# A fused attention and FFN kernel: the first chunk's four value tiles interleaved by V blocks, first loads on one queue, inverse roots on GpSimd

### What does this kernel compute?

```python
def ln(x): m = mean(x, -1); v = var(x, -1); return (x - m) / sqrt(v + 1e-5)
# layer 1: attention over 4096 fixed key and value tokens, D = 1024
g = gelu(ln(x) @ K.T)                          # exact gelu
w = g / norm(g, axis=-1) * sqrt(4096)
x = x + ln(w @ V)
# layer 2: FFN on y = ln(x); y_prev is y shifted down by one row within a batch
xr = mu_r * y + (1 - mu_r) * y_prev ; xk = mu_k * y + (1 - mu_k) * y_prev
x = x + ln(sigmoid(xr @ W_r.T) * (relu(xk @ W_k.T) ** 2 @ W_v.T))
```

### Which lines change?

Three things are changed.

- The four x tiles of chunk 0 are loaded in the order in which VectorE takes them, all by SyncE's queue, and none by ScalarE's.
- Chunk 0 has two PSUM tiles `ps_e`, for value tiles 0 and 1, over all the `ps_s` banks and the transposing bank; tiles 2 and 3 have `ps_o`. All four tiles go side by side, V block by V block; the sums of squares come after the first V block, and tile 1, whose bank lies over that of the sums, does its first two V blocks after those sums were read. The last two V blocks (16 matmuls a tile) are done tile by tile. Tiles 2 and 3 are evicted within chunk 1's scores.
- The inverse root of each layer norm but the first four is taken by GpSimd: one power of -0.5, one product for the bias. VectorE's `scale_bias` is gone. GpSimd's program carries these roots between its residual additions.

The diff, without semaphores and with two of four like functions left out:

```diff
@@ -142,10 +146,8 @@
             ps_o = [ps(actx, f"ps_o{i}", [128, 1024], F32) for i in range(2)]
         with ExitStack() as ectx:
-            ps_e = ps(ectx, "ps_e", [128, 1024], F32)
-        SIDE = 3
+            ps_e = [ps(ectx, f"ps_e{i}", [128, 1024], F32) for i in range(2)]
...
@@ -162,7 +164,7 @@
             return lnb0[i] if c == 1 else ln1b[(BASE[c] + i) % 2]
         def attn_bank(n):
-            return (ps_o[1], ps_e)[n] if n < 2 else ps_o[n % 2]
+            return ps_e[n] if n < 2 else ps_o[n % 2]
         with ExitStack() as bctx:
...
@@ -192,7 +194,9 @@
         def sp_program():
             sp.dma_start(out=xr[0], in_=xin[0:128, :]).then_inc(s_xr[0], 16)
+            sp.dma_start(out=xr[1], in_=xin[128:256, :]).then_inc(s_xr[1], 16)
             sp.dma_start(out=yb[0], in_=xin[256:384, :]).then_inc(s_x0[0], 16)
+            sp.dma_start(out=yb[1], in_=xin[384:512, :]).then_inc(s_x0[1], 16)
             sp.dma_start(out=mur_sb, in_=mur).then_inc(s_mur, 16)
             sp.dma_start(out=muk_sb, in_=muk).then_inc(s_muk, 16)
             sp.dma_start(out=msk_sb, in_=msk).then_inc(s_msk, 16)
...
@@ -356,16 +361,87 @@
                 pool.tensor_tensor(out=yb[n % 2], in0=yb[n % 2], in1=xr[n % 2], op=ALU.add
                                    ).then_inc(s_x1, 1)
-            for n in range(BASE[-1]):
-                residual(n)
-            pool.wait_ge(p_s, NSB * NCH)
-            for name, dram, dst in (("k", wkT, Wk_sb), ("r", wrT, Wr_sb), ("v", wvT, Wv_sb)):
-                for h in range(2):
-                    pool.dma_start(out=dst[:, h * 4096:(h + 1) * 4096],
-                                   in_=dram[h * 128:(h + 1) * 128, :]).then_inc(s_w[name][h], 16)
-            for n in range(BASE[-1], NTALL):
-                residual(n)
+            roots = 0
+            def root(st, done, mask=None):
+                nonlocal roots
+                r, b = st[:, 20:21], st[:, 21:22]
+                pool.tensor_tensor(out=r, in0=st[:, 14:15], in1=half, op=ALU.pow
+                                   ).then_inc(s_root, 1)
+                roots += 1
+                pool.wait_ge(s_root, roots)
+                if mask is not None:
+                    pool.tensor_tensor(out=r, in0=r, in1=mask, op=ALU.mult).then_inc(s_root, 1)
+                    roots += 1
+                    pool.wait_ge(s_root, roots)
+                pool.tensor_scalar(out=b, in0=st[:, 12:13], scalar1=r, scalar2=-1.0,
+                                   op0=ALU.mult, op1=ALU.mult).then_inc(done, 1)
+            def ln1_root(c, i):
+                n = BASE[c] + i
+                pool.wait_ge(s_v1, n + 1 - 4)
+                root(st1[n % 2], s_ln1)
+            def attn_root(c, t):
+                n = BASE[c] + t
+                pool.wait_ge(s_vp, n + 1)
+                root(stp[n % 2], s_post)
+            def ln2_root(c, t):
+                n = BASE[c] + t
+                pool.wait_ge(s_v2, n + 1)
+                if t >= TILES[c]:
+                    pool.wait_ge(s_msk, 16)
+                root(st2[n % 2], s_ln2, msk_sb[:, 0:1] if t >= TILES[c] else None)
+            def out_root(u):
+                pool.wait_ge(s_vy, u + 1)
+                root(sto[u % 2], s_yst)
+            def load_weights():
+                pool.wait_ge(p_s, NSB * NCH)
+                for name, dram, dst in (("k", wkT, Wk_sb), ("r", wrT, Wr_sb), ("v", wvT, Wv_sb)):
+                    for h in range(2):
+                        pool.dma_start(out=dst[:, h * 4096:(h + 1) * 4096],
+                                       in_=dram[h * 128:(h + 1) * 128, :]).then_inc(s_w[name][h], 16)
+            pool.wait_ge(s_half, 1)
+            for c in range(NCH):
+                if c == 1:
+                    attn_root(0, 2)
+                    residual(2)
+                    ln2_root(0, 1)
+                if c > 0:
+                    attn_root(c - 1, NT[c - 1] - 1)
+                    if c == 1:
+                        ln2_root(0, 2)
+                    residual(BASE[c] - 1)
+                    ln2_root(c - 1, NT[c - 1] - 1)
+                if c == NCH - 1:
+                    load_weights()
+                if c == 0:
+                    for i in range(NT[1]):
+                        ln1_root(1, i)
+                    attn_root(0, 0)
+                    residual(0)
+                    attn_root(0, 1)
+                    residual(1)
+                    ln2_root(0, 0)
+                    continue
+                for w in range(NT[c]):
+                    if w >= 1:
+                        attn_root(c, w - 1)
+                    for i in ln1_during(c, w):
+                        ln1_root(c + 1, i)
+                    if w >= 1:
+                        residual(BASE[c] + w - 1)
+                        ln2_root(c, w - 1)
+            attn_root(NCH - 1, NT[-1] - 1)
+            residual(NTALL - 1)
+            ln2_root(NCH - 1, NT[-1] - 1)
             for u in range(32):
+                out_root(u)
                 pool.wait_ge(s_x1b[u % 4], 16 * (u // 4 + 1))
                 pool.wait_ge(s_z, u + 1)
                 pool.tensor_tensor(out=x1b[u % 4], in0=x1b[u % 4], in1=zb[u % 2], op=ALU.add
...
@@ -424,7 +500,7 @@
                 o = 128 * w if w < TILES[c] else COLS[c] - 128
                 bank = attn_bank(n)
                 for s in keys:
-                    if s == (8 if c == 0 else 28) and w == 0:
+                    if s == 28 and w == 0 and c > 0:
                         square_sums(c)
                     if c == 0 and w == 0 and s % 4 == 0:
                         pe.wait_ge(s_v[s // 4], 16)
...
@@ -453,13 +529,20 @@
                     scores(c, s)
                 if c == 0:
                     pe.wait_ge(s_gel, NSB)
                     for j in range(6):
-                        for w in range(SIDE):
+                        for w in (0, 2, 3):
                             values(0, w, range(4 * j, 4 * j + 4))
-                    for w in range(SIDE):
+                        if j == 0:
+                            square_sums(0)
+                            continue
+                        if j == 1:
+                            pe.wait_ge(s_l2, 1)
+                            values(0, 1, range(4))
+                        values(0, 1, range(4 * j, 4 * j + 4))
+                    for w in range(4):
                         values(0, w, range(24, NSB))
-                    pe.wait_ge(s_yat, 1)
-                    values(0, 3, range(NSB))
                     continue
                 for w in range(NT[c]):
                     pe.wait_ge(s_yat, BASE[c] + w - 1)
...
@@ -554,8 +637,6 @@
                 act.activation(out=ln2b[n % 2], in_=yb[n % 2], func=AF.Identity,
                                bias=st[:, 21:22], scale=st[:, 20:21]).then_inc(s_n2, 1)
-            act.dma_start(out=xr[1], in_=xin[128:256, :]).then_inc(s_xr[1], 16)
-            act.dma_start(out=yb[1], in_=xin[384:512, :]).then_inc(s_x0[1], 16)
             act.wait_ge(s_ones, 1)
             act.activation(out=warm, in_=ones, func=AF.Gelu).then_inc(s_warm, 1)
             for i in range(2):
...
@@ -567,9 +648,13 @@
                     act.activation(out=gT[:, s * 512:s * 512 + COLS[c]],
                                    in_=ps_s[use % 3][:, 0:COLS[c]], func=AF.Gelu
                                    ).then_inc(s_gel, 1)
-                    if c > 0 and s == (5 if c == 1 else 4):
+                    if c == 1 and s == 3:
+                        attn_rows(0, 2)
+                    if c == 1 and s == 6:
+                        ln2_rows(0, 1)
+                    if c > 0 and s == (7 if c == 1 else 4):
                         attn_rows(c - 1, NT[c - 1] - 1)
-                    if c == 1 and s == 8:
+                    if c == 1 and s == 10:
                         ln2_rows(0, 2)
                     if c > 0 and s == 13:
                         ln2_rows(c - 1, NT[c - 1] - 1)
...
@@ -579,8 +664,6 @@
                     attn_rows(0, 0)
                     attn_rows(0, 1)
                     ln2_rows(0, 0)
-                    attn_rows(0, 2)
-                    ln2_rows(0, 1)
                     continue
                 for w in range(NT[c]):
                     if w >= 1:
...
@@ -636,30 +719,6 @@
                 step += 1
                 dve.wait_ge(s_step, step)
-            def scale_bias(st, sem_done, mask=None):
-                v, sh, y0 = st[:, 14:15], st[:, 15:16], st[:, 16:17]
-                a, y1, a2 = st[:, 17:18], st[:, 18:19], st[:, 19:20]
-                r, b = st[:, 20:21], st[:, 21:22]
-                stepped(dve.tensor_scalar(out=sh.bitcast(I32), in0=v.bitcast(I32), scalar1=1,
-                                          scalar2=None, op0=ALU.logical_shift_right))
-                stepped(dve.tensor_scalar(out=y0.bitcast(I32), in0=sh.bitcast(I32),
-                                          scalar1=-1.0, scalar2=float(MAGIC),
-                                          op0=ALU.mult, op1=ALU.add))
```

(50 more changed lines are left out.)

### What does the profiler show before the change?

The page is one execution under the profiler, slowest core; times in us unless marked ns, Lnnn a source line. Parts: engine busy times, 40 slices in busy tenths (PEclk is TensorE's granted clock), DMA queues, the critical chain, the costliest instruction groups (busy, mean ns, idle before and its releaser), DMA issues.

```text
span 1283.6 us, 20121 instructions; the slowest of 8 cores (1280.4 to 1283.6 us)
## 1 busy us (share of the span) xinstructions
PE 1242.5 (97%) x6050; PEld 588.5 (46%) x6050; DVE 923.5 (72%) x2214; ACT 417.5 (33%) x579; POOL 171.5 (13%) x94
## 2 busy tenths in 40 slices
PE   3998999999999999999999999999998999999996
PEld 1443554554554644444444444444443444444442
DVE  4772697686886877876876786687668777877745
ACT  1321332332423423322422332231143344433442
POOL 2000200201001001001001001101212211322222
PEclk9999999999999999999999999999998999999998
DMA  9998503303313143033114303235962454433231
GB/s 174 195 173 141 183 16 83 132 9 83 116 34 123 42 99 115 9 100 121 44 36 113 107 9 99 91 76 88 208 166 103 132 129 133 133 130 117 83 132 65
DMA packets 95162, 132.93 MB, mean 104 GB/s; under 512 B 67520, under 2 KB 67520, under 8 KB 92240
## 3 DMA queue, kind: packets, MB, share of 16 engines
q1 hardware_dynamic: 91600, 107.54, 28.1%
q0 software_dynamic: 3168, 23.07, 10.8%
q10 hardware_dynamic: 288, 1.05, 0.3%
HBM read 96.48 MB, written 42.21 MB: 108 GB/s over the span
## 4 chain that ended last, share of the span: by engine, by line
PE 95%; DVE 3%; DMA 1%; issue 1%; another core or an unknown queue 0%; ACT 0%; POOL 0%; DVEq 0%; SPq 0%; ACTq 0%; POOLq 0%
PE ps_s L403 35%; PE ps_o L434 35%; PE ps_k L478 9%; PE ps_v L508 8%; PE ps_r L493 8%; PE ps_e L434 1%; DMA yb<-xin 1%; DVE xrT L808 1%; DVE zb L818 0%; DVE sto L665 0%; DVE sto L664 0%; PE ps_o L382 0%; POOL x1b L371 0%; DVE xkT L808 0%
## 5 line engine op out<-in xcount | busy, mean ns | idle before, releaser
L434 PE MATMUL ps_o<-V_sb,gT 128*128 128x512 bf16 x2048 | 446.8, 379 | 4.3 <-DMA V_sb<-vv 3.3
L403 PE MATMUL ps_s<-ln1T,K_sb 128*128 128x512 bf16 (+2 forms) x2304 | 446.2, 356 | 1.1 <-DVE ln1T L702 1.1
L403 PEld LDWEIGHTS ps_s<-ln1T,K_sb 128*128 128x128 bf16 x2304 | 225.7, 98 | 220.4 <-issue 4.0
L434 PEld LDWEIGHTS ps_o<-V_sb,gT 128*128 128x128 bf16 x2048 | 199.6, 98 | 244.1 <-issue 5.5
L567 ACT ACTIVATE gT<-ps_s 128x512 bf16<-128x512 f32 (+2 forms) x288 | 158.0, 550 | 264.1 <-PE ps_s L403 263.9
L755 DVE TENSOR_TENSOR tmp<-gT 128x512 f32<-128x512 bf16 (+2 forms) x279 | 185.0, 665 | 54.0 <-ACT gT L567 33.8
L356 POOL TENSOR_TENSOR yb<-yb,xr 128x1024 f32<-128x1024 f32 x33 | 79.2, 2399 | 800.9 <-ACT yb L543 800.9
L763 DVE TENSOR_TENSOR acc<-acc,tmp 128x512 f32<-128x512 f32 (+2 forms) x279 | 179.3, 643 | 1.3 <-DVE acc L763 0.5
L478 PE MATMUL ps_k<-xkT,Wk_sb 128*128 128x512 bf16 x512 | 114.8, 386 | 3.4 <-ACT rl L605 3.4
L493 PE MATMUL ps_r<-Wr_sb,xrT 128*128 128x512 bf16 x512 | 115.7, 379 | 0.0
L508 PE MATMUL ps_v<-Wv_sb,kaT 128*128 128x512 bf16 x512 | 115.7, 379 | 0.0
(11 more groups left out here) (94 smaller groups left out, 645.7 us busy)
## 6 DMA issues: line engine op xcount, KB each, us to landing
x1s<-yb SPq DMA_DIRECT2D x32, 512.0 KB, 2.9
x1b<-x1s SPq DMA_DIRECT2D x32, 512.0 KB, 3.2
out<-x1b SPq DMA_DIRECT2D x32, 512.0 KB, 2.6
xr<-xin SPq DMA_DIRECT2D x31, 512.0 KB, 4.6
xa<-xin SPq DMA_DIRECT2D x27, 512.0 KB, 5.7
ln2d<-ln2b SPq DMA_DIRECT2D x33, 256.0 KB, 2.3
K_sb<-kT POOLq DMA_DIRECT2D x8, 1024.0 KB, 35.8
V_sb<-vv POOLq DMA_DIRECT2D x8, 1024.0 KB, 83.2
```

The source lines that it names most:

```text
L403: i = pe.matmul(ps_s[use % 3][:, 0:COLS[c]], K_sb[:, o + d * 512:o + d * 512 + 128], ln1T[:, d * 512:d * 512 + COLS[c]], start=(d == 0), s ...
L434: i = pe.matmul(bank[:, h * 512:(h + 1) * 512], gT[:, s * 512 + o:s * 512 + o + 128], V_sb[:, s * D + h * 512:s * D + (h + 1) * 512], star ...
```

### How fast was the old version?

| | before |
| --- | --- |
| time, median of 3 runs | 1286.09 us (1284.23 to 1286.64) |
| profiled execution: its time, its span on the slowest core | 1284.64 us, 1283.6 us |
| spans of the 8 cores | 1280.4 to 1283.6 us |
| busy: TensorE, VectorE, ScalarE, GpSimd | 97%, 72%, 33%, 13% |
| granted TensorE clock, 120 to 140 us; the stretches around it | 0.91; 1.00 |
| TensorE share of the chain that ended last | 95% |
| one scaled copy of a 128x1024 value tile on ScalarE | 1205 ns mean |
| one residual addition of 128x1024 on GpSimd | 2399 ns mean |
| GpSimd: memset of 128x2 elements | 99 ns |
| chunk 0, tile 0: moments and variance term on VectorE | 122.04 to 124.17 us |
| its inverse root on VectorE, to the start of the copy on ScalarE | 124.28 to 126.31 us |
| chunk 0: K's DMA issues begin | 8.78 us |

### Faster or slower?

Faster: a run takes 0.71% less time than it did.

The changed kernel takes 0.9929 of the time before, with a 95% interval of 0.9912 to 0.9947, so it is faster by 0.7%, about 9 us: four executions took 1276.28 to 1277.26 us, against 1284.23 to 1286.64 us. In some executions of these kernels the cores of one die, or two of them, had a lower mean granted clock than the others (two of the changed kernel's, at 0.83 to 0.87 on one die, took 1474.79 and 1505.29 us), and the times here leave such executions out.

A forecast was written before the change was run, and what follows sets the result against it. TensorE was taken to bound the kernel, so only an earlier start, filled gaps or a shorter tail count. Savings of 1.3 + 5.1 - 0.7 + 1.0 = 6.7 us gave 1279.4 us, between 1275.0 and 1283.5 us.

The forecast's parts named there:

- The roots taken from VectorE elsewhere free an engine that is not on the chain.: Inverse roots outside start, chunk 0 and tail: moving them off VectorE gains nothing, as TensorE is 95% of the chain.
- Start, 1.3 us: Before the first scores: x tiles in order on one queue let moments finish sooner; up to 2 us, counted as 1.3.
- Chunk 0, 5.1 us: Chunk 0's values: the 3.3 us wait for the last V block and about 1.85 us of slower clock both go.
- Against it, 0.7 us for chunk 1's start: Chunk 1's scores wait for tiles 0 and 1 with little matmul work behind them; a loss of 0.7 us is charged.
- A root on GpSimd in about 1 us: Chunk 1's start: the chain for tiles 0 and 1 just fits if a GpSimd root takes about 1 us.
- the rival in which a power takes 4 us: GpSimd power some 4 us: chunk 1's start waits 5 us, tail grows 3 us, time 1289 us; slower given 0.06.
- Tail, 1.0 us: End of kernel: the last root, 1.9 us on VectorE, takes perhaps 0.9 us on GpSimd, saving 1.0 us.

### Why the number was right and the reasons were not

The prediction was 1279.4 us, 1275.0 to 1283.5; about 1277 us was measured. The number holds by luck: the gain came from a place that the prediction had ruled out, and the gain that it counted on was lost again.

**The main cause.** The kernel became faster because the FFN's inverse roots left VectorE. In the FFN's first chunk VectorE was late; ScalarE waited for its root, and TensorE waited 3.39 us for ScalarE at the start of the second chunk and then ran at a granted clock of 0.50. Without the roots the wait is gone, and the FFN takes 331.7 us from its first matmul to the end of its last instead of 338.1 us. With the FFN's roots alone moved to GpSimd, and nothing else of the change, the kernel took 1279.0 us against 1285.4 us of before (a ratio of 0.9947), three quarters of what the whole change gives (0.9929). With the loads and chunk 0's order alone it took 1292.1 us, slower than before. That it was VectorE's time, and not a shorter way of the root to ScalarE, is shown by the changed kernel with the old root's operations put back on VectorE for nothing: the wait was there again, and the kernel took 1306.95 us. How much of VectorE's time was the roots' own work, and how much the GpSimd additions that it was held under, stays open.

**"The roots taken from VectorE elsewhere free an engine that is not on the chain."** This is the step that failed, and it hid 6.4 of the 7.4 us by which the two profiled spans differ. It rested on TensorE's 95% of the chain. But VectorE had 3% of that chain, most of it in one stretch (954 to 981 us), and the waits that the prediction went by were those of the first 240 us. A share of the whole span says little about one wait; TensorE's list of waits over the whole span shows it in one line: `ps_k` waiting for relu, once, 3.4 us.

**Start, 1.3 us.** The prediction meant to save up to 2 us because, in order on one queue, no two tiles' moments would be left when the last tile lands. The last tile's moments did end at 13.75 us instead of 16.22 us, but for another reason: the first tile landed 2.2 us sooner. VectorE's first moments, before and after:

```profile
8.09 0.69 DVE L664 BATCH_NORM_STATS2 st<-xr 128x6 f32<-128x512 f32 x1 [8.09 <-DMA xr<-xin]
```

```profile
5.88 0.69 DVE L723 BATCH_NORM_STATS2 st<-xr 128x6 f32<-128x512 f32 x1 [5.88 <-DMA xr<-xin]
```

On the eight cores they begin at 6.4 to 8.3 us before and at 4.8 to 5.9 us after; with the old loads and only the FFN's roots moved they begin at 7.2 to 8.7 us, so it is the new loads that do it. In the kernel before, six of the eight cores had no wait for a later tile at all. On the profiled cores the earlier start was worth 2.5 us at the first scores and 2.1 us at the first values; two short waits for K, 1.0 us in all, lie between.

**Chunk 0, 5.1 us.** The prediction took away the wait for the last V block and the slower clock behind it. Right in mechanism and size: from the first value to the first scores of chunk 1 took 60.6 us before and 55.5 us after, 5.1 us less, with no wait for V. (Over the eight cores it is 58.4 to 62.9 us before and 55.5 us on each after.)

**Against it, 0.7 us for chunk 1's start.** Chunk 1's scores grew by 7.2 us, ten times this term. The prediction followed tiles 0 and 1 up to chunk 1's first scores, and there its estimate held: chunk 1 began with no wait, and 0.6 us of waiting for gelu came soon after. It did not follow tiles 2 and 3, whose eviction had been moved into chunk 1's scores. ScalarE does their copies between gelus in a fixed order; the last of them waited for a root whose moments VectorE took only behind its first squares. TensorE waited 3.8 us and then ran at a lower clock, and chunk 1's scores took 49.0 us instead of 41.8 us. With that one copy moved seven gelu blocks later these scores took 42.6 us, 0.7 us more than before, and the kernel took 1270.75 us (one execution): what chunk 0 gained was real, and the place of one instruction cost it.

**A root on GpSimd in about 1 us.** At the end of the kernel the power took 0.56 us and the product 0.27 us, in the middle of the FFN 0.9 and 0.6 us on average. The estimate was good, and the rival in which a power takes 4 us did not happen.

**Tail, 1.0 us.** The last root was to take that much less on GpSimd. 0.9 us was measured: from the last matmul's end to the end of the span 12.2 us before and 11.3 us after.

So chunk 0, the root's price and the tail came out as estimated, the start brought about 2 us instead of 1.3 us, 0.7 us should have been 7.2 us, and 0 us for VectorE's relief in the FFN should have been 6.4 us. The two large errors are of nearly the same size and of opposite sign, which is why the sum came out well.

### What carries over to other kernels?

Read the bottleneck engine's list of waits over the whole span before an engine is called off the path: a wait of 3.4 us that happens once is 0.3% of the span and invisible in shares, and with the slower clock behind it it cost 6.4 us here. When evictions are moved under another stage, follow every one of them through the in-order program of the engine that does them, not only those that the next stage waits for by name; a copy placed ahead of its input stops all that stands behind it. After a gain at one place, compare the starts of stages in both traces: a sum can be right with two wrong terms in it.

### What did the runs show of the hardware?

VectorE operations with two inputs in SBUF ended only after the GpSimd addition of two SBUF tensors under which they began, at both sizes seen here: a mix of 128x512 that takes 0.7 us took 2.84 us under an addition of 2.72 us, and an operation on 128x1 elements that takes 0.22 us took 2.21 us under one of 2.35 us. The moments of a tile, with one input, took their 0.69 us under an addition too (at 962.47 us in the changed kernel, under the one from 961.15 to 963.51 us). The Trainium skill, page "SBUF — State Buffer", section "Who interferes with whom", states this rule: a VectorE instruction with two SBUF inputs contends with a GpSimd instruction that reads SBUF, and the one that starts second is blocked. The traces agree. What it means for planning: 1.9 us of tiny operations a tile, added to VectorE's program at two different places and needed by nothing, made the kernel 17 and 30 us longer (1294 and 1307 us instead of 1277 us), and which operations were held under the additions changed with the place.
